# L2 feed-forward: LayerNorm on GpSimd, rounding of the gated values on ScalarE, two clips left out

**Profile.** The page is one execution under the profiler, slowest core; times in us unless marked ns, Lnnn a source line. Parts: engine busy times, 40 slices in busy tenths (PEclk is TensorE's granted clock), DMA queues, the critical chain, the costliest instruction groups (busy, mean ns, idle before and its releaser), DMA issues. The chain is left out here.

```text
span 2930.9 us, 48991 instructions
## 1 busy us (share of the span) xinstructions
PE 2434.5 (83%) x18522; PEld 1697.5 (58%) x18594; DVE 1634.2 (56%) x4551; ACT 1257.8 (43%) x2498; POOL 567.7 (19%) x682
## 2 busy tenths in 40 slices
PE   5999999599898998988999996999988454888462
PEld 2777777477777777776665662455545222566341
DVE  4999999445445454447555653444443794444401
ACT  3767666345554455535332321333333452443130
POOL 2444444000000000002000004222121113210324
PEclk9999999799999999999999995999999555999576
DMA  2000000200000000010000000000000002000122
GB/s 80 4 3 3 2 3 1 96 1 0 0 0 0 0 0 0 0 48 13 1 1 0 0 1 11 2 1 2 2 2 2 1 0 65 2 2 2 42 63 68
DMA packets 36031, 38.23 MB, mean 13 GB/s; under 512 B 5488, under 2 KB 29872, under 8 KB 35248
## 3 DMA queue, kind: packets, MB, share of 16 engines
q1 hardware_dynamic: 28160, 23.34, 2.5%
q10 hardware_dynamic: 5680, 8.75, 0.9%
q0 software_dynamic: 2048, 4.20, 0.5%
HBM read 27.88 MB, written 8.39 MB: 12 GB/s over the span
## 5 line engine op out<-in xcount | busy, mean ns | idle before, releaser
L133 POOL TENSOR_TENSOR f_rstd<-f_var,minus_half 128x1 f32<-128x1 f32 (+1 forms) x136 | 79.2, 600 | 1042.8 <-DVE f_var L115 817.2
L1574 DVE TENSOR_REDUCE a_low<-a_s 128x4 f32<-128x820 f32 x128 | 129.4, 1011 | 250.5 <-PE a_s L1294 250.5
L755 DVE SCALAR_TENSOR_TENSOR f_hh<-f_ps,f_bu,f_hg 128x256 f32<-128x256 f32 x256 | 111.3, 479 | 166.6 <-ACT f_hg L639 166.6
L639 ACT ACTIVATE f_hg<-f_ps,f_bg 128x256 f32<-128x256 f32 x256 | 106.9, 471 | 206.8 <-PE f_ps L581 206.7
L1049 ACT ACTIVATE f_silu<-f_up 128x512 f32<-128x512 f32 x128 | 76.5, 597 | 237.0 <-PE f_up L997 236.8
L1125 DVE TENSOR_TENSOR f_hid<-f_silu,f_up 128x512 f32<-128x512 f32 x128 | 87.8, 687 | 116.6 <-ACT f_silu L1049 109.5
L590 PE MATMUL f_ps<-f_hh,f_wd 128*128 128x256 f32 x512 | 133.0, 382 | 16.4 <-DVE f_hh L755 16.4
L996 PE MATMUL f_up<-f_xt,f1w_w 128*128 128x512 f32 x256 | 135.3, 611 | 8.9 <-DVE f_hid L1125 8.7
L1006 PEld LDWEIGHTS f_y<-f1w_w,f_hid 128*128 128x128 f32 x1024 | 123.1, 192 | 26.8 <-issue 26.8
L581 PE MATMUL f_ps<-f_sl_all,f_wg 128*128 128x256 f32 x512 | 133.0, 382 | 5.8 <-ACT f_t_all L635 5.8
L997 PE MATMUL f_up<-f_xt,f1w_w 128*128 128x512 f32 x256 | 133.3, 603 | 0.0
(11 more groups left out here) (448 smaller groups left out, 6007.9 us busy)
## 6 DMA issues: line engine op xcount, KB each, us to landing
f1w_w<-in_L_ffn_W ACTq DMA_DIRECT2D x3, 1024.0 KB, 8.2
a_c<-in_ctx SPq DMA_DIRECT2D x64, 38.5 KB
f_wg<-in_L_ffn_Wg SPq DMA_DIRECT2D x1, 2048.0 KB, 9.3
f_wu<-in_L_ffn_Wu SPq DMA_DIRECT2D x1, 2048.0 KB, 13.7
f3w_w<-in_L_ffn_w ACTq DMA_DIRECT2D x1, 2048.0 KB, 8.3
f_rows_in<-f_zeros SPq DMA_DIRECT2D x4, 512.0 KB, 4.0
f_rows<-f_rows_in SPq DMA_DIRECT2D x8, 256.0 KB, 5.1
f_rows_out<-f_rows SPq DMA_DIRECT2D x8, 256.0 KB, 2.3
```

The source lines that it names most:

```text
L133: pool.tensor_tensor(out, in_, m.minus_half[0:in_.shape[0], 0:n], ALU.pow).then_inc(done, 1)
L639: ge = act.activation(hg[e % 2][:, c, :], gate_ps[e % 2][:, c, :], ACT.Gelu, bias=bg[:, e, c:c + 1])
L755: mul = dve.scalar_tensor_tensor(hh[k][:, c, :], up_ps[k][:, c, :], bu[:, e, c:c + 1], hg[k][:, c, :], ALU.add, ALU.mult)
L1574: dve.tensor_reduce(low_g, s_ps[:, :, 0:2 * SK].rearrange("p g (j n) -> p g j n", j=PAIR), AX.X, ALU.max, negate=True).then_inc(s.mx, 1)
```

**Timings so far.**

| what | value |
|---|---|
| time, median of 3 runs | 2934.99 us (2932.24 to 2935.0) |
| the profiled execution, its own time | 2932.61 us |
| its span | 2930.9 us |
| mean granted TensorE clock, whole span | 0.903 of full speed |
| busy share of the whole span: PE, DVE, ACT, POOL | 83%, 56%, 43%, 19% |
| granted TensorE clock in this stage, from 2300 us on | 0.50 |
| ACT `f_hq` L2152 starts, first and last of the 32 | 2307.1 and 2444.7 us |
| DVE `f_xn` L2207 (normalise), 128x128, x32 | 11.1 us, 346 ns each |
| DVE `f_xn` L2236 (clip of x), 128x128, x32 | 7.0 us, 218 ns each |
| ACT `f_sg` L2161 (SiLU), 128x512, x32 | 22.0 us, 687 ns each |
| POOL `f_rstd` L133 (inverse root) in this stage, x32 | 17.6 us, 551 ns each |

**Computes.**

```python
def _weight_quant(w):
    scale = 1.0 / jnp.clip(jnp.mean(jnp.abs(w)), 1e-05)
    wq = jnp.clip(jnp.round(w * scale), -1.0, 1.0) / scale
    return w + jax.lax.stop_gradient(wq - w)

def _act_quant(x):
    scale = 127.0 / jnp.clip(jnp.max(jnp.abs(x), axis=-1, keepdims=True), 1e-05)
    xq = jnp.clip(jnp.round(x * scale), -128.0, 127.0) / scale
    return x + jax.lax.stop_gradient(xq - x)

def _bitlinear(x, w):
    return jnp.einsum('bsi,oi->bso', _act_quant(x), _weight_quant(w))
gate = jax.nn.silu(_bitlinear(x, w_gate))
up = _bitlinear(x, w_up)
return _bitlinear(gate * up, w_down)
...
x = x + jnp.tanh(g_ffn[2]) * _L2_ffn_ref(_layernorm(x, axis=-1), L2_ffn_w_gate, L2_ffn_w_up, L2_ffn_w_down)
```

**Modification.** Three pieces move or go, each 32 times: the normalisation of x goes from VectorE to GpSimd, behind the inverse root; `round_h` goes from VectorE to ScalarE as an activation with scale and bias; the clips `clip_x` and `clip_q` go, and `integers_x` and `integers_h` read the rounded values directly. GpSimd's order is written out for all 8 turns by a new function, in place of the loop.

```diff
+def unrolled(eng, turns, lanes, places, steps):
+    lag = places // lanes
+    for i in range(places + min(steps), places * (turns + 1) + lag * (lanes - 1)):
+        turn, i = i // places - 1, i % places
+        for l in sorted(range(lanes), key=lambda l: (i - lag * l) % places):
+            place = (i - lag * l) % places
+            own_turn = turn if i >= lag * l else turn - 1
+            if place in steps and 0 <= own_turn < turns:
+                steps[place](own_turn, l)
+            if place - places in steps and 0 <= own_turn + 1 < turns:
+                steps[place - places](own_turn + 1, l)
...
             def integers_x(t, l):
-                act.wait_ge(s.xb, nth(t, l))
-                act.activation(lane[l].xq[:], lane[l].xn[:], ACT.Identity, bias=less_round[:]).then_inc(s.xq, 1)
+                act.wait_ge(s.xa, nth(t, l))
+                act.activation(lane[l].xq[:], lane[l].xa[:], ACT.Identity, bias=less_round[:]).then_inc(s.xq, 1)
+
+            def round_h(t, l):
+                act.wait_ge(s.hqs, nth(t, l))
+                act.activation(lane[l].sg[:], lane[l].h[:], ACT.Identity, bias=plus_round[:], scale=lane[l].qs[:, 1:2]
+                               ).then_inc(s.ha, 1)
 
             def integers_h(t, l):
-                act.wait_ge(s.hb, nth(t, l))
-                act.activation(lane[l].hq[:], lane[l].h[:], ACT.Identity, bias=less_round[:]).then_inc(s.hq, 1)
+                act.wait_ge(s.ha, nth(t, l))
+                act.activation(lane[l].hq[:], lane[l].sg[:], ACT.Identity, bias=less_round[:]).then_inc(s.hq, 1)
...
             staggered(act, TURNS, LANES, PLACES, {
-                -1: integers_x, 0: copy_xt, 1: silu, 8: integers_h, 9: copy_ht})
+                -1: integers_x, 0: copy_xt, 1: silu, 7: round_h, 8: integers_h, 9: copy_ht})
...
-            staggered(pool, TURNS, LANES, PLACES, {-7: root_ln})
+            def normalise(t, l):
+                pool.wait_ge(s.rstd, nth(t, l))
+                pool.tensor_scalar(lane[l].xn[:], m.x[:, bass.ds((t * LANES + l) * D, D)], lane[l].mv[:, 0:1],
+                                  lane[l].rstd[:], ALU.subtract, ALU.mult).then_inc(s.xn, 1)
+
+            unrolled(pool, TURNS, LANES, PLACES, {-7: root_ln, -6: normalise})
...
             staggered(dve, TURNS, LANES, PLACES, {
-                -7: stats, -6: normalise, -5: maximum, -4: clip, -3: scale, -2: round_x, -1: clip_x,
-                3: hidden, 4: maximum_h, 5: clip_h, 6: scale_h, 7: round_h, 8: clip_q, 12: residual})
+                -7: stats, -5: maximum, -4: clip, -3: scale, -2: round_x,
+                3: hidden, 4: maximum_h, 5: clip_h, 6: scale_h, 12: residual})
```

More of the change, by code:

```diff
@@ L2080, in l2_ffn @@
     s = semaphores(nc, ctx, "f2", "lr wsum wsum_ps wmean wclip wscale wr1 wr2 wq wg stats mv var_eps rstd xn mx clip rcp qs dq xa "
-                   "xb xq xt_ps xt gu_ps sg h hmx hclip hrcp hqs hdq ha hb hq ht_ps ht y_ps x")
+                   "xq xt_ps xt gu_ps sg h hmx hclip hrcp hqs hdq ha hq ht_ps ht y_ps x")
     def nth(turn, lane):
@@ L2096, in l2_ffn @@
         ones = sb("ones", [128, 128])
-        less_round = sb("less_round", [128, 1])
+        less_round, plus_round = sb("less_round", [128, 1]), sb("plus_round", [128, 1])
         lane = [Names(
@@ L2165, in copy_ht @@
                 act.copy(lane[l].ht[:], ps_b[l][:, 0:FC * S].rearrange("p (c n) -> p c n", c=FC)).then_inc(s.ht, 1)
-            act.wait_ge(s.lr, 1)
+            act.wait_ge(s.lr, 2)
             staggered(act, TURNS, LANES, PLACES, {
-                -1: integers_x, 0: copy_xt, 1: silu, 8: integers_h, 9: copy_ht})
+                -1: integers_x, 0: copy_xt, 1: silu, 7: round_h, 8: integers_h, 9: copy_ht})
         @block.gpsimd
@@ L2173, in _ @@
             pool.memset(less_round[:], -ROUND).then_inc(s.lr, 1)
+            pool.memset(plus_round[:], ROUND).then_inc(s.lr, 1)
             pool.memset(ones[:], 1.0).then_inc(s.wsum, 1)
@@ L2203, in stats @@
                 token_stats(dve, m, s, lane[l], t * LANES + l, nth(t, l))
[L2205 to L2208, removed]
             def maximum(t, l):
@@ L2232, in round_x @@
                                   ).then_inc(s.xa, 1)
[L2234 to L2237, removed]
             def hidden(t, l):
@@ L2260, in scale_h @@
                 dve.tensor_scalar(lane[l].qs[:, 1:2], lane[l].rcp[:, 1:2], 127.0, None, ALU.mult).then_inc(s.hqs, 1)
[L2262 to L2270, removed]
             def residual(t, l):
```

**Estimate beforehand.** VectorE bounds the stage at 4.53 us a batch; afterwards ScalarE's fixed order bounds it at about 3.95 us. Saving 0.58 us in each of 32 batches, 18.6 us, takes 2934.99 us to 2917 us, range 2906 to 2925.

**After the run.** Run time went down by 0.64%.

With the change the kernel took 2916.02 us (median of 6 runs, 2906.18 to 2920.67), against 2933.8 us for the kernel before in the same comparison (6 runs, 2929.97 to 2943.42). The ratio is 0.9936, with a 95% interval of 0.992 to 0.9951, so it is 0.5 to 0.8% faster. The ratios in this document are those of the comparison, from all its runs, and not quotients of the medians. The profiled execution took 2920.67 us and has a span of 2918.7 us at a mean granted clock of 0.905.

The account below looks back on a forecast made before the run.

Parts of the forecast that it names:

- VectorE bounds the stage before: In this stage before the change, VectorE was said to be busy 18.87 of 20 us, the others half or less.
- ScalarE's order becomes the bound: After the change, ScalarE's fixed order with its waits for TensorE was to set each batch at about 3.95 us.
- The new pass costs what the integers of h cost: ScalarE's added rounding of h over 128x512 was to take 0.72 us a batch.
- a tenth off at two joints: Overlap of neighbouring ScalarE instructions was to cut its batch from 4.12 us to about 3.95 us.
- VectorE freed to about 3.4 us a batch: VectorE, losing about 1.1 us of slots per batch, could then run a batch in about 3.4 us.
- GpSimd's slower normalisation stays off the path: On GpSimd the normalisation of x was to take 0.80 us, plus 0.55 us for the root, without lengthening the batch.
- 18.6 us from 32 batches of 0.58 us: Total saving claimed for the stage: 0.58 us in each of 32 batches, 18.6 us.
- filling and draining little: The stage's filling and draining were to change little; no size was given.
- The way to a slower kernel: ScalarE's new pass waits for VectorE's scale; closing within one batch gives 6.5 us a batch, about 2998 us; slower 0.03.

**Why the prediction was right, and what it did not see.**

Measured: 2916.02 us against 2933.8 us before, ratio 0.9936 (95% interval 0.992 to 0.9951). The main cause is that VectorE, which bounded this stage, loses work until ScalarE's fixed order bounds it at 4.00 us a batch in place of 4.53. The two clips left out are enough for that: the kernel before without them, and with nothing moved, shortened the stage from 162.0 to 143.4 us, 18.6 us, where the whole change shortened it to 143.8 us, 18.2 us. On top of the clips the two moves together added nothing.

- **VectorE bounds the stage before: right.** It was busy for 18.87 of 20 us there, and two of its instructions fewer gave 18.6 us. That the other engines are busy for half of that or less was misread: TensorE had 10.10 us, 54% of it, and ScalarE 11.10 us, 59%. The sum does not use it.
- **ScalarE's order becomes the bound, at about 3.95 us a batch: right.** It was 4.00 us: 2.82 us from the integers of x to the copy of the transposed h, 0.46 us to the new pass, 0.72 us to the next integers of x. With the pass issued a second time a batch took 4.70 us; with the pass put back on VectorE it took 3.67 us on average and the stage 132.5 us.
- **The new pass costs what the integers of h cost, 0.72 us: its duration was off.** It measured 823 ns beside 724 ns, but the next instruction started 0.72 us after it. The prediction had taken a tenth off at two joints of a chain of 4.12 us, which is 3.92 us, and called it about 3.95. At the copy the overlap came as forecast (0.58 us long, 0.46 us to the next start); at the new pass the longer duration uses it up, and the sum missed by 0.05 us a batch. The new pass takes its scale and its bias from tiles, the other only its bias. The Trainium skill ("ScalarE: Activation LUTs", section "What ACT_TABLE_LOAD costs") gives 186 ns + 0.833 ns per element and about 93 ns for each pointer operand, and says that neighbours overlap by about 93 ns. By that the pass is an estimated 799 ns and the integers 706 ns. The trace agrees: the two took 823 and 724 ns, 99 ns apart, and 0.10 us lie between the pass's duration and its slot. The two passes also differ in the type that they write, which no run here separates.
- **VectorE freed to about 3.4 us a batch: too little.** In the kernel after its work is about 3.15 us of the 4.00. The gated product starts 1.04 us after the rounding of x (2375.22 to 2376.26), 0.75 us of it marked as the wait for ScalarE, where 0.19 us is enough in the kernel without the clips and with nothing moved (2373.32 to 2373.51); so 0.85 us are to spare. The estimate counted the slots of the four instructions and not the wait that goes with one of them: with the normalisation on VectorE, 0.23 us pass ahead of it for GpSimd's root, and they go with it. This changed nothing in the sum, as ScalarE was the bound.
- **GpSimd's slower normalisation stays off the path: right.** It took 801 ns, and the stage did not change when it was put back on VectorE (143.9 us against 143.8). That holds at 4.00 us a batch: with the rounding back on VectorE, five batches had VectorE wait 0.17 or 0.18 us for it.
- **18.6 us from 32 batches of 0.58 us, filling and draining little: right by size.** It was 0.53 us for each steady batch, 17.0 us in 32, and 18.2 us for the stage, and the medians differ by 17.8 us.
- **The way to a slower kernel, the chain between VectorE and ScalarE closing within one batch: did not happen.** ScalarE's pass waited for VectorE's scale 0.2 us in all 32 batches.

What the prediction did not see is how the gain divides. It summed the whole of what VectorE loses and then took the larger of two bounds, which gives the right total, but the two clips alone (slots of 0.13 and 0.34 us) already bring VectorE to 4.03 us a batch, level with ScalarE's new 4.00 us. The opposite, both moves with the clips kept, was not run: 4.53 us less the rounding's slot of 0.39 us and the 0.49 us of the normalisation gives an estimated 3.65 us for VectorE, also below 4.00, so the moves may have been enough as well. What is shown is that they are not needed for the gain. The move of the rounding to ScalarE, made to relieve VectorE, is what holds the kernel at 4.00 us: with that one piece back on VectorE, and the clips and the normalisation as in the change, the whole kernel took 2898.72 us, ratio 0.9901 (0.9872 to 0.993) to the kernel before. The intervals of the two ratios overlap by a little (0.992 to 0.993), and clock dips elsewhere move the total by several us; the stage, 132.5 us against 143.8 in one profiled execution of each, settles it: 27 steady batches took 3.67 us on average against 4.00.

Neither move has a worth of its own. The normalisation on GpSimd gained 0.1 us with the rounding on ScalarE, and with the rounding on VectorE 10.9 us (stage 143.4 us with only the clips left out, 132.5 us with the normalisation moved as well; GpSimd's written-out order came with it and was not run by itself). That the normalisation on VectorE waits for GpSimd's root is seen in the trace; that this wait is nearly half of those 10.9 us is worked out (0.23 of the 0.49 us that the normalisation holds VectorE for) and was not run by itself.

**What to carry to other kernels.**

Before moving a piece to an engine that looks half idle, walk that engine's order over one period and add its waits for results of its own earlier pieces; here they did not shrink to make room (a second pass came on top in full, 4.70 us a batch for 4.00), and busy share hides them (ScalarE bounded this stage at 15.26 of 20 us busy). When a change has several parts that unload one engine, price them one by one against the next bound: here, past the point where the two engines meet, a further move off the first gained nothing, and the one that lengthened the second engine's order lost. Count with a moved instruction the wait that it carried.

**What the runs showed of the hardware beyond that.**

- Two activations of 128x512 fp32 input on ScalarE that differ in a scale taken from a tile and in the output type took 823 and 724 ns. Neighbours with no wait between them started 0.10 to 0.12 us before the end of the one ahead.
- VectorE and GpSimd side by side: with the rounding of h back on VectorE and the normalisation on GpSimd, the two run at the same time. GpSimd's timeline, then VectorE's, in that kernel:

```profile
2374.34 0.80 POOL L2196 TENSOR_SCALAR f_xn<-x_res,f_mv,f_rstd 128x128 f32<-128x128 f32 x1
```

```profile
2374.22 0.74 DVE L2251 SCALAR_TENSOR_TENSOR f_h<-f_ps,f_dq,f_sg 128x512 f32<-128x512 f32 x1
2374.88 0.54 DVE L2273 TENSOR_SCALAR f_sg<-f_h,f_qs 128x512 f32<-128x512 f32 x1
2375.34 0.27 DVE L2227 TENSOR_REDUCE f_mx<-f_xn 128x1 f32<-128x128 f32 x1
```

  The rounding shows 0.54 us here and a slot of 0.46 us, against 0.48 and 0.39 us in the kernel with only the clips left out, where GpSimd has no normalisation. So in such a batch the pair costs VectorE about 0.07 us. In five batches it fell the other way: the rounding took its usual 0.48 us, GpSimd's normalisation 1.06 us in place of 0.80, VectorE waited for it, and the batch took 3.80 us in place of 3.60. GpSimd's root had taken 0.66 us in them and not 0.56, and its normalisation started 0.43 or 0.44 us before the rounding, where it starts 0.53 or 0.54 us before it in the other steady batches. The Trainium skill ("SBUF — State Buffer", section "SBUF: two separate sides") has VectorE in its two-port modes and GpSimd hold a shared pair of ports exclusively, the loser waiting for the whole instruction. The trace agrees in that one slows the other, but not in the size: GpSimd's instruction runs on for 0.26 us after the rounding starts, by its reported span, and the rounding is only 0.06 us longer; and in the five batches the instruction that had started first is the one that grew. The measurement decides for this kernel; whether the span reported for GpSimd is its time on the port, and whether the rounding runs in a two-port mode, stays open.
- TensorE stayed at a granted clock of 0.50, the 1.2 GHz level, from 2340 to 2400 us in all six kernels, with its busy time between 9.14 and 12.63 us of 20.
